# Flamingo block on one core: scores 15 units ahead of the exponentials instead of 11, longer hand-overs, and one PSUM copy per batch on VectorE instead of ScalarE

**Profile.** One profiled execution on the slowest core, in us unless ns is written; L12 is line 12 of the kernel. 1 busy time (PEld: TensorE's weight loads), 2 busy tenths in 40 slices (PEclk: granted clock), 3 DMA queues, 4 the chain that ended last, 5 costly groups with the idle time before them and its releaser, 6 DMA issues.

```text
span 241.5 us, 4963 instructions
## 1 busy us (share of the span) xinstructions
PE 194.3 (80%) x1809; PEld 113.0 (47%) x1809; DVE 175.5 (73%) x393; ACT 165.4 (68%) x270; POOL 99.2 (41%) x208
## 2 busy tenths in 40 slices
PE   5649887757777877868868868879899899899992
PEld 4536534334344344434434433435267567476561
DVE  7869378648598667757757667799486996968635
ACT  2673748786787686786786786777678476683870
POOL 2497635185384685485476473222140020020000
PEclk9755559999999999999999999999999999999999
DMA  4990000000000000000000000000000110200202
GB/s 118 287 370 33 1 3 4 3 3 5 4 1 3 4 1 5 3 1 7 1 5 3 4 1 5 1 3 5 0 3 0 57 33 1 87 3 0 87 3 87
DMA packets 10615, 7.53 MB, mean 31 GB/s; under 512 B 5088, under 2 KB 10336, under 8 KB 10592
## 3 DMA queue, kind: packets, MB, share of 16 engines
q1 hardware_dynamic: 8832, 6.95, 8.9%
q10 hardware_dynamic: 1760, 0.27, 0.8%
HBM read 4.86 MB, written 2.10 MB: 29 GB/s over the span
## 4 chain that ended last, share of the span: by engine, by line
PE 48%; ACT 23%; DVE 12%; issue 10%; POOL 4%; ACTq 2%; DVEq 0%; POOLq 0%
ACT QT L376 11%; PE PO L797 8%; PE PQ L753 7%; PE PS L769 6%; ACT P L419 6%; PE PS L868 5%; PE PT L783 4%; PE PX L805 4%; PE PT L953 4%; ACT OS L423 3%; DVE HP L583 3%; DVE YS L716 2%; DVE X L720 2%; PE PX L953 2%; PE PO L953 2%
## 5 line engine op out<-in xcount | busy, mean ns | idle before, releaser
L419 ACT ACTIVATE P<-PT 128x512 f32<-128x512 f32 x128 | 76.1, 608 | 37.7 <-PE PT L783 37.6
L589 DVE TENSOR_REDUCE NM<-PS 128x4 f32<-128x512 f32 x128 | 83.5, 677 | 14.1 <-PE PS L769 14.1
L769 PE MATMUL PS<-KTA,QT 64*128 64x128 bf16 x512 | 47.0, 230 | 6.4 <-DVE NM L589 4.5
L783 PE MATMUL PT<-QT,KTA 64*128 64x512 f16 x128 | 46.9, 395 | 5.4 <-ACT P L419 5.4
L769 PEld LDWEIGHTS PS<-KTA,QT 64*128 64x128 f16 x512 | 29.7, 99 | 40.3 <-DVE NM L589 16.8
L797 PE MATMUL PO<-P,VA 128*32 128x512 f32 x256 | 35.0, 619 | 0.0
L753 PE MATMUL PQ<-IDH,QS 128*128 128x128 f16 x248 | 20.8, 231 | 17.1 <-ACT QT L376 15.6
L384 ACT ACTIVATE HF<-PS,UN 128x512 f32<-128x512 f32 x32 | 22.1, 689 | 18.0 <-PE PS L868 16.6
L583 DVE TENSOR_TENSOR HP<-HF,HP 128x512 f16<-128x512 f32 x32 | 22.0, 688 | 14.3 <-ACT HP L393 14.2
L868 PE MATMUL PS<-XT,UT 128*128 128x512 f16 x128 | 31.9, 379 | 0.5 <-DVE XT L579 0.5
L269 POOL TENSOR_SCALAR MS<-NM 128x16 f32<-128x16 f32 x32 | 8.3, 258 | 57.3 <-DVE NM L589 56.4
(11 more groups left out here) (111 smaller groups left out, 257.5 us busy)
## 6 DMA issues: line engine op xcount, KB each, us to landing
out<-X SPq DMA_DIRECT2D x16, 128.0 KB, 1.7
X<-in_x SPq DMA_DIRECT2D x3, 512.0 KB, 9.5
UW<-in_L_ffn_up_weight SPq DMA_DIRECT2D x1, 1024.0 KB, 9.7
DW<-in_L_ffn_down_weight SPq DMA_DIRECT2D x1, 1024.0 KB, 9.9
QT<-MT SPq DMA_DIRECT2D x32, 8.0 KB
X<-in_x SPq DMA_DIRECT2D x1, 384.0 KB, 4.8
CTX<-in_ctx SPq DMA_DIRECT2D x1, 384.0 KB, 7.1
X<-in_x ACTq DMA_DIRECT2D x1, 128.0 KB, 2.4
```

Source lines behind the costliest of these rows:

```text
L419: nc.scalar.activation(P[t % 2][:, c, :], PT_[c % 2][:, :], ACT.Exp, scale=SCALE).then_inc(exp_done, 1)
L589: nc.vector.tensor_reduce(NM[b % 2][:, c // 4, c % 2, c // 2 % 2, :], PS_[u % 3][:, :].rearrange("p (g t) -> p g t", g=G), AX.X, ALU.max, ...
L769: last = nc.tensor.matmul(PS_[u % 3][:, g * 128:(g + 1) * 128], QT[b % 3][rows, c // 2, g * 128:(g + 1) * 128], KTA[rows, b, c // 2 * 128: ...
L783: nc.tensor.matmul(PT_[c % 2][:, :], KTA[rows, b, c // 2 * 128:c // 2 * 128 + 128], QT[b % 3][rows, c // 2, :], start=True, stop=True).the ...
```

**Old kernel.**

| | before |
|---|---|
| device time, median of 3 (range) | 243.75 us (241.36 to 245.54) |
| profiled execution, own time | 243.54 us |
| its span | 241.5 us |
| busy PE / DVE / ACT / POOL | 194.3 / 175.5 / 165.4 / 99.2 us |
| mean granted TensorE clock | 0.943 |

**Computes.**

```
x: (16, 128, 256) f32    ctx: (16, 128, 64) f32    32 query heads, 8 key/value heads, head size 8
xn   = layernorm(x)
q    = xn as (16, 8 kv heads, 4 groups, 128, 8);   k = v = ctx as (16, 8, 128, 8)
attn = softmax(q @ k^T / sqrt(8))
x    = x + tanh(g_xattn) * (attn @ v)
h    = relu((layernorm(x) @ sign(up_w)^T) * up_scale)            # 1024 hidden
y    = (h @ sign(down_w)^T) * down_scale * output_scale
out  = x + tanh(g_ffn) * y
```

**Modification.**

- The loop starts one step of t earlier (t = -2). Scores are issued four units further ahead (c + 7 instead of c + 3), and so are the maxima (c + 4), so that scores are 15 units ahead of the shifted product instead of 11.
- VectorE copies the first half of each batch's transposed queries out of PQ; ScalarE keeps the second half. The transposes are at c = 5 and c = 1, the copies at c = 6 and c = 2.
- Both transposes of the maxima's parts go to PX, so PQ holds only queries (and keys) in the loop. Copying out the attention sums (OS) moves from c = 3 to c = 4, and their transpose and normalisation go almost one batch later.
- GpSimd makes queries four batches ahead instead of three, and clears the value tile's padding after the queries of batch 2 instead of before them.
- Near the end of the loop the signs' transposes, the token transposes and the up projections of the first FFN group are placed one batch earlier or more, five up projections lie in the loop instead of three, and for three of them VectorE makes the fp32 hidden tile (HF) from PSUM in place of ScalarE.

```diff
 (GpSimd)
-            nc.gpsimd.memset(va[0]...), five of them
+            layer_norm(2, 1)
+            high_queries(2)
+            pool.wait_ge(hi_ready, halves_of(2))
+            low_queries(2, slice(0, QH))
             for t in range(-1, B + 1):
...
-                if has(t, 3):
-                    layer_norm(t + 3, 1 if t + 3 < GB else (t + 3) // GB + 1)
-                    high_queries(t + 3)
+                if has(t, 4):
+                    layer_norm(t + 4, 1 if t + 4 < GB else (t + 4) // GB + 1)
+                    high_queries(t + 4)
...
+                if t == -1:
+                    nc.gpsimd.memset(va[0]...), five of them
 (ScalarE)
-            for t in range(-1, B + 1):
+            for t in range(-2, B + 1):
...
-                    if c == 3 and has(t, -1):
+                    if c == 2 and has(t, 2) and t > -2:
+                        stacked_out(t + 2, 1)
+                    if c == 4 and has(t, -1):
                         act.wait_ge(pv_done, 2 * t)
                         nc.scalar.copy(OS[(t - 1) % 2][:, :], PO[:, :]).then_inc(os_ready, 1)
-                    if c in (1, 7) and has(t, 2):
-                        stacked_out(t + 2, c // 4)
...
 (VectorE)
+            def stacked_out(b):
+                dve.wait_ge(qtr_done, 2 * b + 1)
+                if b >= 3:
+                    dve.wait_ge(t_done, NC * (b - 3) + 4)
+                nc.vector.tensor_copy(QT[b % 3][:, 0:2, :].rearrange("p a n -> p (a n)"),
+                                      PQh[:, 0:1024]).then_inc(qt_ready[0], 1)
...
-            for t in range(-1, B + 1):
+            for t in range(-2, B + 1):
                 for c in range(NC):
-                    if has(t, 1):
-                        maxima(t + 1, c)
-                    if c == 1 and has(t, 0):
-                        shift_out(t, 1)
-                    if c == 5 and has(t, 1):
+                    if 0 <= NC * (t + 1) + c + 4 < NC * B:
+                        maxima(NC * (t + 1) + c + 4)
+                    if c == 1 and has(t, -2):
+                        normalise(t - 2)
+                    if c == 4 and has(t, 1):
                         shift_out(t + 1, 0)
-                    if c == 6 and has(t, -1):
-                        normalise(t - 1)
+                    if c == 6 and has(t, 3) and t > -2:
+                        stacked_out(t + 3)
+                    if c == 7 and has(t, 1):
+                        shift_out(t + 1, 1)
...
+                    if (t, c) in ((B - 1, 5), (B - 1, 7), (B, 0)):
+                        ...
+                        nc.vector.tensor_scalar(HF[k % 2][:, :], PS_[k][:, :], UN[:, k:k + 1], 0.0, ALU.mult,
+                                                ALU.max).then_inc(hfd_ready, 1)
...
 (TensorE)
-                    if NC * (t + 1) + c + 3 < NC * B:
-                        scores(NC * (t + 1) + c + 3)
+                    if 0 <= NC * (t + 1) + c + 7 < NC * B:
+                        scores(NC * (t + 1) + c + 7)
                     if has(t, 0):
                         shifted(t, c)
...
-                    if c == 0: shift_back(t, 1), stack(t + 2, 0, PQh)
-                    if c == 1: sums(t - 1, 1)
-                    if c == 4: shift_back(t + 1, 0), queries_back(t - 1)
-                    if c == 5: sums(t, 0)
-                    if c == 6: stack(t + 2, 1, PQh)
+                    if c == 0: queries_back(t - 2)
+                    if c == 1: stack(t + 2, 1, PQh)
+                    if c == 2: sums(t - 1, 1)
+                    if c == 3: shift_back(t + 1, 0)
+                    if c == 5: stack(t + 3, 0, PQh)
+                    if c == 6: shift_back(t + 1, 1), sums(t, 0)
...
-                    if k < HK and not (n == 0 and k < 3):
+                    if k < HK and not (n == 0 and k < 5):
                         up(n, k)
```

More of the change, by code:

```diff
@@ L159, in flamingo_kernel @@
         xtr_done, xt_ready = sem("xtr_done"), sem("xt_ready")
-        up_done, hf_ready, hh_ready, hl_ready, down_done, y_done = (
-            sem(n) for n in ("up_done", "hf_ready", "hh_ready", "hl_ready", "down_done", "y_done"))
+        up_done, hf_ready, hfd_ready, hh_ready, hl_ready, down_done, y_done = (
+            sem(n) for n in ("up_done", "hf_ready", "hfd_ready", "hh_ready", "hl_ready", "down_done", "y_done"))
         ys_ready, y_ready, stored = sem("ys_ready"), sem("y_ready"), sem("stored")
@@ L284, in _ @@
             low_queries(1, slice(0, QH))
[L285 to L289, removed]
-            for t in range(-1, B + 1):
[L292 to L295, removed]
+            layer_norm(2, 1)
+            high_queries(2)
+            pool.wait_ge(hi_ready, halves_of(2))
+            low_queries(2, slice(0, QH))
+            for t in range(-1, B + 1):
+                if has(t, 1):
+                    shift_halves(t + 1, 0)
+                if t in (0, 1, 4):
+                    inverse_roots({0: 2, 1: 3, 4: 4}[t])
+                if has(t, 4):
+                    layer_norm(t + 4, 1 if t + 4 < GB else (t + 4) // GB + 1)
+                    high_queries(t + 4)
                 if has(t, -2):
                     add_attention(t - 2)
-                if has(t, 3):
-                    layer_norm(t + 3, 1 if t + 3 < GB else (t + 3) // GB + 1)
-                    high_queries(t + 3)
                 if has(t, 1):
[L302 to L306, removed]
+                    shift_halves(t + 1, 1)
+                if t == -1:
+                    nc.gpsimd.memset(va[0][:, :, :, D:D + 1], 1.0).then_inc(v_ready, 1)
+                    nc.gpsimd.memset(va[1][:, :, :, 16 + D:17 + D], 1.0).then_inc(v_ready, 1)
+                    nc.gpsimd.memset(va[0][:, :, :, D + 1:32], 0.0).then_inc(v_ready, 1)
+                    nc.gpsimd.memset(va[1][:, :, :, 0:16], 0.0).then_inc(v_ready, 1)
+                    nc.gpsimd.memset(va[1][:, :, :, 17 + D:32], 0.0).then_inc(v_ready, 1)
+                if has(t, 4):
+                    pool.wait_ge(hi_ready, halves_of(t + 4))
+                    low_queries(t + 4, slice(0, QH))
+                if t == B - 3:
                     pool.wait_ge(ve2_ready, 1)
@@ L420, in _ @@
                                              scale=SCALE).then_inc(exp_done, 1)
-                    if c == 3 and has(t, -1):
+                    if c == 2 and has(t, 2) and t > -2:
+                        stacked_out(t + 2, 1)
+                    if c == 4 and has(t, -1):
                         act.wait_ge(pv_done, 2 * t)
                         nc.scalar.copy(OS[(t - 1) % 2][:, :], PO[:, :]).then_inc(os_ready, 1)
-                    if c in (1, 7) and has(t, 2):
-                        stacked_out(t + 2, c // 4)
-                    if t == -1:
[L427 to L431, removed]
+                    if c == 6 and t == -2:
+                        stacked_out(1, 0)
+                    if t == -2:
+                        if c == 5:
+                            middle()
+                        if c == 7:
+                            values()
+                    if t == -1:
+                        if c in (3, 4, 7):
+                            keys_out({3: 2, 4: 3, 7: 4}[c])
                     if t in (0, 1) and c in (1, 6):
                         sign(0, 2 * t + c // 6)
-                    if t == 1 and c == 3:
+                    if t == 1 and c == 4:
                         keys_out(6)
@@ L437, in _ @@
                         sign(1, 2 * (t - 2) + c // 6)
[L438 to L450, removed]
+                    if t == B - 2 and c in (1, 2):
+                        act.wait_ge(xn_ready, 1)
+                        high = nc.scalar.copy(XH[:, 0, 2 * c - 2:2 * c, :], XN[:, 2 * c - 2:2 * c, :])
+                        if c == 2:
+                            high.then_inc(xh_ready, 1)
+                    if (t, c) in ((B - 1, 4), (B - 1, 6), (B, 0)):
+                        k = {4: 0, 6: 1, 0: 2}[c]
+                        act.wait_ge(un_ready, 1)
+                        act.wait_ge(up_done, k + 1)
+                        nc.scalar.activation(HP[k][:, 0, :], PS_[k][:, :], ACT.Relu,
+                                             scale=UN[:, k:k + 1]).then_inc(hh_ready, 1)
+                    if t == B and c == 2:
+                        hidden(0, 3, True, True)
+            for k in range(4, HK):
                 hidden(0, k, True, True)
@@ L584, in hidden_low, with maxima @@
                                         ALU.subtract).then_inc(hl_ready, 1)
-            def maxima(b, c):
-                u = NC * b + c
+            def maxima(u):
+                b, c = u // NC, u % NC
                 dve.wait_ge(s_done, u + 1)
@@ L629, in _ @@
             high_rest(1)
-            for t in range(-1, B + 1):
+            for t in range(-2, B + 1):
                 for c in range(NC):
-                    if has(t, 1):
-                        maxima(t + 1, c)
-                    if c == 1 and has(t, 0):
-                        shift_out(t, 1)
```

(138 more changed lines are left out.)

26 lines of the change are left out of this document (1 added, 25 removed).

**Estimate beforehand.** It took hand-overs through bank PQ to bound the 8.86 us batch, with no engine full. Batches near 8.1 us gain 11 us; fill costs 3, clears return 1, FFN work 2: net about 10 less, 233.5 us, range 227 to 241.

**Effect.** Slower: a run takes 2.6% more time than it did.

The changed kernel takes 248.89 us (median of 4 runs, 248.47 to 249.22). The ratio to the kernel before is 1.026, with a 95% interval of 1.017 to 1.035: it is slower, where 233.5 us was forecast; whether by more than 2% is not settled. The ratio is taken to the two faster of four runs of the kernel before (241.36 and 243.75 us), because the other two (245.31 and 245.54 us) lie over 1.5% above the fastest and count as slow; against all four, with a median of 244.53 us, it is 1.018. The profiled execution took 248.47 us, its span is 246.6 us (before: 241.5).

The account below looks back on a forecast made before the run.

Parts of the forecast that it names:

- The loop through the one PSUM bank for transposed queries: Steady loop: hand-overs through bank PQ, with two ScalarE copies of 1.01 us, set the 8.86 us batch and would stop binding.
- the busy times forecast for TensorE, ScalarE and VectorE: Steady batch after the change: the three engines would need 6.92, 5.66 and 6.93 us.
- a period near 8.1 us: Steady loop: each batch would take about 0.75 us less than 8.86 us, over some 15 batches, gaining 11 us.
- pairing: Steady loop: TensorE and ScalarE tied through two PT buffers, with sums of about 1 us in TensorE's queue, would remain.
- The strongest path to the other side: Steady loop: VectorE at 6.93 us plus extras sets 8.8 us or more; about 246 us; slower by over 2%: 0.06.
- 3 us of longer fill, 1 of it returned by the later padding clears: Start: four more units of fill cost some 3 us; padding clears moved behind the queries return about 1.
- 2 us returned at the end by earlier feed-forward work: End of the loop: FFN work placed earlier would return 2 us.

**Why the prediction was wrong.**

**The main cause.** The kernel came out slower because the start grew by 7.2 us and the loop, which should have paid for it, gave only 3.2 us. The first exponential came 6.0 us later (32.8 us against 26.8) and the first four batches took 1.2 us more. The nine steady batches fell only from 8.86 to 8.51 us each, because the new order alone was worth 1.01 us a batch and the copy on VectorE took 0.66 us of that back: the hand-overs between VectorE's in-order queue and TensorE had become what sets a batch. With VectorE's three copies moved one step further away from the TensorE work that they read (its normalisation and the transposes ahead of it moved one step later together), and nothing taken out, a batch took 7.22 us and the kernel 237.71 us, ratio 0.967 to the kernel before (245.94 us beside that run). With only the copy of the queries put back on ScalarE it took 7.85 us a batch and 242.64 us in all, ratio 0.986 to the same.

**What was right.** The loop through the one PSUM bank for transposed queries, with ScalarE's two copies of 1.01 us, was on the chain that set the batch before and left it. The batch became shorter, VectorE's copy took 0.69 us against an assumed 0.68, and the busy times forecast for TensorE, ScalarE and VectorE (6.92, 5.66 and 6.93 us) came out at 6.88, 5.86 and 6.58 us. But these hand-overs fill only 5.0 of the 8.86 us. The rest of the chain, which the prediction left unread, runs through an exponential, ScalarE's copy of the attention sums and TensorE's transposes and sums, all in the two engines' queues:

```profile
89.83 0.62 ACT P L419
90.45 0.49 ACT OS L423
...
90.98 0.65 PE PX L805 x4
...
91.96 1.00 PE PO L797 x8
```

So the batch before was already a to-and-fro between two queues, TensorE's and ScalarE's, and not a loop through one bank alone.

**The step that failed: a period near 8.1 us.** The prediction added up busy time (6.92, 5.66 and 6.93 us on TensorE, ScalarE and VectorE), saw slack on all three and added about 1.2 us for pairing. It looked for the pairing at the two PT buffers between TensorE and ScalarE. It was between TensorE and VectorE. VectorE takes maxima and small jobs from one queue in program order. In the changed kernel each small job stood one step behind the TensorE work that it reads, while the maximum in the same step stood three behind its scores. While VectorE waits for such a job no maximum runs, so the lead of three score buffers shrinks to that one step: VectorE sat idle 0.56 us before the normalisation, 0.79 us before a 0.21 us copy and 0.54 us before the 0.69 us copy, and TensorE then waited for the maxima behind them (29.2 us over the kernel). The chain then runs through the jobs themselves, and the copy of 0.69 us cost 0.66 us a batch. For the other jobs this is read from the chain, not measured. The strongest path to the other side was named (VectorE "becomes the new clock of the loop at 8.8 us or more"), but it was argued from VectorE's load. The load was not it: the kernel at 7.22 us a batch has the same load.

That VectorE lets no later maximum pass a waiting copy agrees with the Trainium skill, "TensorE: Matmul & The Clock Gate", section "Architectural detail", which calls the queues of ScalarE and VectorE strictly first in, first out. The timeline shows it: no maximum ran in those 0.54 us and 0.79 us.

**The second step that failed: 3 us of longer fill, 1 of it returned by the later padding clears.** The start cost 6.0 us, and 7.2 us with the first four batches. The prediction took four more units at somewhat under a microsecond each and did not read the start's own chain. There, from 22 to 27 us, TensorE runs one step in about 1.5 us, since every step has scores of 0.54 us and a bank of transposes of 0.97 us at a granted clock of 0.50 (1.2 GHz). With scores 11 units ahead again, the first exponential came at 31.4 us; with the first three scores also issued first, at 30.0 us. The first four batches then took 41.9 us in place of 43.5 us, so the lead and the late first scores account for 4.3 us of the 7.2 us; the other 2.9 us were not isolated. The trace of the changed kernel shows what stands in the way after the first exponential. It is GpSimd's queue, in the chain of waits:

```profile
28.15 1.23 POOL VA L305
29.37 0.89 POOL VA L306
...
30.68 0.55 POOL QS L228
31.23 1.14 issue
...
33.16 1.05 POOL RS L223
...
34.23 0.16 DVE NB L521
...
34.73 0.60 DVE NM L600
...
35.46 0.26 PE PS L794
```

The padding clears, which were to return 1 us, stand ahead of the inverse roots (L223) that VectorE waits for before its next maximum, and TensorE sat idle 2.69 us before the scores at 35.46 us. The first batch took 14.3 us, against 11.8 before. A second reading fits it too: the granted clock was 0.50 until about 46 us, against about 36 us in the kernel before, so more of that batch ran at 1.2 GHz. In the kernel before with only the copy moved, where the clock was 1.00 from 28 us on, the first batch took 9.1 us. No run moved the clears or the roots and none held the clock, so how the rest of the 7.2 us divides stays open. In the kernel before the same clears stood in the chain too, from 13.69 to 16.55 us: the move put them in another place and did not take them off it.

**The third: 2 us returned at the end by earlier feed-forward work.** No net gain is to be seen there. The last three batches took 1.3 us more and the rest 0.3 us less. The next group's statistics began 4.4 us after the last exponential ended in both kernels. In the new order two normalisations, with a transpose between them, follow one another just there. The placement is not worthless: in the two runs with 11 units of lead, which put the signs and up projections later again, these same stretches took 4.9 us more. No run changed the placement alone.

**The size of the forecast.** The terms as written summed to 11 us, not the 10 it gave; this changed nothing. The gain was taken over some 15 batches, but only nine ran at the steady pace, and the first four and last three lost 2.5 us together. Even at 7.22 us a batch, well below the 8.1 us that was forecast, the kernel took 237.71 us and not 233.5 us, so the terms for the start and the end were off by themselves. The copy alone in the old order gained nothing either: a steady batch took 9.02 us in place of 8.86 us, and VectorE's queue waited 1.57 us for the bank that ScalarE's other copy still held up. That kernel took 250.64 us, ratio 1.029, but most of the difference in the profiled execution is two batches at a low clock, 7.2 us longer together.

**What to carry to other kernels.**

An engine with slack in the sum can still set the period. For each small job in an in-order queue, count how many steps it stands behind the work that it reads, beside how many the queue's main work stands behind its own: take the smaller number as the real lead. This is a rule read from one kernel: lengthening three such hand-overs by a step added no work and took a batch from 8.51 to 7.22 us. A copy moved to an engine with slack was not free while its hand-over was one step long (0.66 us a batch here, for 0.69 us of copy); what it costs with the longer hand-over was not measured. Price a deeper pipeline from the start's own rows, at the clock and with the queues of the start, and ask what stands in each queue ahead of the next thing that everyone waits for. Compare stretch by stretch as well as in total: a run that undoes one part of a change can gain in one stretch what it loses in another.

**What was not expected of the hardware.**

- VectorE's subtraction of two tiles in on-chip memory took 0.94 us in the kernel before, beside GpSimd memsets, and 1.88 us in the changed kernel, where a GpSimd subtraction had begun 0.57 us ahead of it. With the scores 11 ahead VectorE's subtraction began first, by 0.22 us, and took 0.95 us; GpSimd's took 2.22 us instead of 1.64 us, and VectorE's plain copy of 3072 bf16 behind it, 0.96 us elsewhere, took 2.28 us. In each pair the instruction that began later was lengthened, by nearly the time that the other still had to run. The trace of the changed kernel:

```profile
15.75 1.64 POOL L228 TENSOR_TENSOR QS<-Q,QS 128x768 f16<-128x768 f32 x1
...
16.32 1.88 DVE L493 TENSOR_TENSOR KP<-KR,KP 128x768 bf16<-128x768 f32 x1
```

  This agrees with the Trainium skill, "GPSIMD Engine Reference", section "Specifications", by which GpSimd and VectorE share their interfaces to on-chip memory and contend where VectorE's instruction has two inputs there or runs in a two-port mode. A reordering of one engine's queue can therefore lengthen the other's work.
- A small change of order can bring a low-clock stretch into the middle of the loop: in the kernel before with only the copy moved, the granted clock averaged 0.71 and 0.60 over two batches, and these took 12.6 and 12.3 us. TensorE had been busy 2.54 us of the 4 us from 68 us on; shortly after them the clock fell. Only one execution was profiled, but the mean granted clock of all four was low, 0.908 to 0.935, against 0.943 to 0.971 in the seven runs of the kernel before beside them.
- The clock column has to be read beside durations. In the kernel with VectorE's jobs one step later it shows 1.00 from 20 to 26 us, yet eight transposes there took 1.04 us, as they do at 0.50 in the other runs; at 1.00 in the loop they take 0.62 us.
